# Attention logits in two row halves, softmax by pairs of tiles, and k placed in its slots by DMA

### What does this kernel compute?

```python
scale = t_emb @ w_scale
offset = t_emb @ w_offset
h = layer_norm(x) * scale + offset
q = h @ wq / jnp.sqrt(jnp.asarray(d, h.dtype))
q = q.reshape(b, l, NH, KD).transpose(0, 2, 1, 3)
k = (h @ wk).reshape(b, l, NH, KD).transpose(0, 2, 1, 3)
v = (h @ wv).reshape(b, l, NH, KD).transpose(0, 2, 1, 3)
q = rotary_pos_emb(q)
k = rotary_pos_emb(k)
logits = jnp.einsum('bhik,bhjk->bhij', q, k)
a = jax.nn.softmax(logits, axis=-1)
y = jnp.einsum('bhij,bhjv->bhiv', a, v)
y = y.transpose(0, 2, 1, 3).reshape(b, l, d)
x = x + y @ wo
h2 = layer_norm(x, mlp_ln_scale)
h2 = jax.nn.gelu(h2 @ w1) @ w2
return x + h2
```

### Which lines change?

- The features of q and k are reordered by the host, so that heads 0 to 7 lie in partitions 0 to 63 and heads 8 to 15 in partitions 64 to 127; within a half, the head is the partition number modulo 8. The rotation tables are repeated to fit.
- k_spread has 8 slots instead of 16. It is cleared once by GpSimd (each of its two buffers), and in every step eight transfers issued by SyncE copy every eighth partition of kT into its slot. The masked copies of ScalarE and GpSimd are gone, and so is the mask.
- The logits of a batch are two matmuls, one for each half of the partitions, each 256 columns wide. Two tiles form a pair in one PSUM tensor of 1024 columns, the place of the two buffers of 512.
- Maximum, subtraction, exp and transposition each work on a pair: 1024 columns at a time, twice per step.
- The order of the work in the bodies of VectorE, ScalarE and TensorE is changed to fit, and the loops over the middle steps are unrolled.

```diff
-ACT_HEADS = 7
-
-
-def build(nc, x, cond, w_scale, w_offset, wqk, wv, wo, ln_scale, w1, w2, rope, head_mask, identity, out):
+GROUPS = 2
+SLOTS = HEADS // GROUPS
+ROWS = P // GROUPS
+PAIRS = ST // 2
+PAIR_COLS = 2 * HEADS * SEQ
+HALF_ROWS = ROWS // 2
...
-        k_spread = [sb(f"k_spread{u}", [P, HEADS, ST_TOKENS]) for u in range(2)]
+        k_spread = [sb(f"k_spread{u}", [P, SLOTS, ST_TOKENS]) for u in range(2)]
...
-        neg_max = [sb(f"neg_max{u}", [P, HEADS]) for u in range(2)]
-        shifted = [sb(f"shifted{u}", [P, HEADS * SEQ]) for u in range(2)]
-        expd = [sb(f"expd{u}", [P, HEADS * SEQ]) for u in range(2)]
-        eT = [sb(f"eT{u}", [P, HEADS * SEQ]) for u in range(2)]
+        neg_max = [sb(f"neg_max{u}", [P, 2 * HEADS]) for u in range(2)]
+        shifted = [sb(f"shifted{u}", [P, PAIR_COLS]) for u in range(2)]
+        expd = [sb(f"expd{u}", [P, PAIR_COLS]) for u in range(2)]
+        eT = [sb(f"eT{u}", [P, PAIR_COLS]) for u in range(2)]
...
-        bank_log = [pb(f"bank_log{u}", 512) for u in range(2)]
+        bank_log = pb("bank_log", 1024)
...
+            def place_k(m, u, reuse):
+
+                sp.wait_ge(s_kT, m + 1)
+                if reuse:
+                    sp.wait_ge(s_log, PAIRS * (m - 1))
+                for j in range(SLOTS):
+                    sp.dma_start(k_spread[u][j:P:SLOTS, j, :], kT[j:P:SLOTS, :]).then_inc(s_spread, 16)
+
+            sp.wait_ge(s_kzero, 1)
+            place_k(0, 0, False)
+            sp.wait_ge(s_kzero, 2)
+            place_k(1, 1, False)
+            for m in range(2, STEPS):
+                place_k(m, m % 2, True)
+            for g in range(STEPS):
...
-            rope_n = ST * 2 * HEADS
-            rope_src = bank_qk[:, :].rearrange("p (n d) -> p n d", d=HEAD_DIM)
+            rope_n = ST * 2 * GROUPS
+            rope_src = bank_qk[:, :].rearrange("p (n d) -> p n d", d=ROWS)
 
             def rotate_cos(m):
 
                 dve.wait_ge(s_qk, m + 1)
                 dve.wait_ge(s_rot, m)
-                nc.vector.tensor_tensor(rope_a[:, :].rearrange("p (n d) -> p n d", d=HEAD_DIM), rope_src,
-                                        rope_sb[:, 0:1, :].to_broadcast([P, rope_n, HEAD_DIM]), ALU.mult)
+                nc.vector.tensor_tensor(rope_a[:, :].rearrange("p (n d) -> p n d", d=ROWS), rope_src,
+                                        rope_sb[:, 0:1, :].to_broadcast([P, rope_n, ROWS]), ALU.mult)
 
             def rotate_sin(m):
 
-                b = rope_b[:, :].rearrange("p (n d) -> p n d", d=HEAD_DIM)
-                nc.vector.tensor_tensor(b[:, :, 0:HALF], rope_src[:, :, HALF:HEAD_DIM],
-                                        rope_sb[:, 1:2, 0:HALF].to_broadcast([P, rope_n, HALF]), ALU.mult)
-                nc.vector.tensor_tensor(b[:, :, HALF:HEAD_DIM], rope_src[:, :, 0:HALF],
-                                        rope_sb[:, 1:2, HALF:HEAD_DIM].to_broadcast([P, rope_n, HALF]),
+                b = rope_b[:, :].rearrange("p (n d) -> p n d", d=ROWS)
+                nc.vector.tensor_tensor(b[:, :, 0:HALF_ROWS], rope_src[:, :, HALF_ROWS:ROWS],
+                                        rope_sb[:, 1:2, 0:HALF_ROWS].to_broadcast([P, rope_n, HALF_ROWS]), ALU.mult)
+                nc.vector.tensor_tensor(b[:, :, HALF_ROWS:ROWS], rope_src[:, :, 0:HALF_ROWS],
+                                        rope_sb[:, 1:2, HALF_ROWS:ROWS].to_broadcast([P, rope_n, HALF_ROWS]),
                                         ALU.mult).then_inc(s_rope, 1)
 
-            def shift(m, t):
-
-                src = bank_log[t % 2][:, :].rearrange("p (h k) -> p h k", k=SEQ)
-                dve.wait_ge(s_log, ST * m + t + 1)
-                nc.vector.tensor_reduce(neg_max[t % 2][:, :], src, axis=AX_X, op=ALU.max,
+            def shift(m, pair):
+
+                n = PAIRS * m + pair
+                src = bank_log[:, :].rearrange("p (h k) -> p h k", k=SEQ)
+                dve.wait_ge(s_log, n + 1)
+                nc.vector.tensor_reduce(neg_max[pair][:, :], src, axis=AX_X, op=ALU.max,
                                         negate=True).then_inc(s_max, 1)
-                if t >= 2:
-                    dve.wait_ge(s_exp, ST * m + t - 1)
-                else:
-                    dve.wait_ge(s_exp, ST * m)
-                dve.wait_ge(s_max, ST * m + t + 1)
-                nc.vector.tensor_tensor(shifted[t % 2][:, :].rearrange("p (h k) -> p h k", k=SEQ), src,
-                                        neg_max[t % 2][:, :].unsqueeze(2).to_broadcast([P, HEADS, SEQ]),
+                if not (isinstance(m, int) and n == 0):
+                    dve.wait_ge(s_exp, n - 1)
+                dve.wait_ge(s_max, n + 1)
+                nc.vector.tensor_tensor(shifted[pair][:, :].rearrange("p (h k) -> p h k", k=SEQ), src,
+                                        neg_max[pair][:, :].unsqueeze(2).to_broadcast([P, 2 * HEADS, SEQ]),
                                         ALU.add).then_inc(s_shift, 1)
 
-            def transpose_exp(m, t):
-
-                dve.wait_ge(s_exp, ST * m + t + 1)
-                if t >= 2:
-                    dve.wait_ge(s_pv, ST * m + t - 1)
-                else:
-                    dve.wait_ge(s_pv, ST * m)
-                nc.vector.transpose(eT[t % 2][:, :], expd[t % 2][:, :]).then_inc(s_eT, 1)
+            def transpose_exp(m, pair):
+
+                n = PAIRS * m + pair
+                dve.wait_ge(s_exp, n + 1)
+                if not (isinstance(m, int) and n == 0):
+                    dve.wait_ge(s_pv, ST * m + 2 * pair - 2)
+                nc.vector.transpose(eT[pair][:, :], expd[pair][:, :]).then_inc(s_eT, 1)
...
             def body(m, behind, ahead2, ahead3):
                 shift(m, 0)
-                transpose_exp(m, 0)
-                shift(m, 1)
                 if behind:
                     divide(m - 1, 1)
                     transpose_y(m - 1)
-                transpose_exp(m, 1)
-                shift(m, 2)
+                transpose_exp(m, 0)
+                shift(m, 1)
                 if ahead3:
                     modulate(m + 3)
+                transpose_exp(m, 1)
+                divide(m, 0)
+                if behind:
+                    residual(m - 1)
                 if ahead2:
                     rotate_cos(m + 2)
-                transpose_exp(m, 2)
-                shift(m, 3)
-                if ahead2:
                     rotate_sin(m + 2)
-                if behind:
-                    residual(m - 1)
-                divide(m, 0)
-                transpose_exp(m, 3)
-
...
 
-            def spread(m, u, reuse):
-                pool.wait_ge(s_kT, m + 1)
...
             def body(m, u, reuse, ahead2, ahead3):
                 rotate_add(m + 1)
-                spread(m + 1, 1 - u, reuse)
...
             rotate_add(0)
+            nc.gpsimd.memset(k_spread[0][:, :, :], 0.0).then_inc(s_kzero, 1)
             x_inv_sigma(3, 5, 3)
-            pool.wait_ge(s_attn_w, 80)
             add_offset(1, 1, False)
-            spread(0, 0, False)
             add_offset(2, 0, True)
             rotate_add(1)
+            nc.gpsimd.memset(k_spread[1][:, :, :], 0.0).then_inc(s_kzero, 1)
             x_inv_sigma(5, STEPS, 4)
-            spread(1, 1, False)
             add_offset(3, 1, True)
-            with pool.Fori(0, 2) as i:
-                for u in range(2):
-                    body(2 * i + 1 + u, 1 - u, True, True, True)
+            for m in range(1, STEPS - 3):
+                body(m, m % 2, True, True, True)
...
             def evict_qkT(m, u, reuse):
                 act.wait_ge(s_qkT, m + 1)
                 if reuse:
-                    act.wait_ge(s_log, ST * (m - 1))
+                    act.wait_ge(s_log, PAIRS * (m - 1))
                 nc.scalar.activation(qT[u][:, :], bank_qk[:, 0:512], ACT.Copy,
                                      scale=float(DIM) ** -0.5).then_inc(s_qT, 1)
-                act.wait_ge(s_spread_p, m)
-                act.wait_ge(s_spread_a, m)
+                act.wait_ge(s_spread, 16 * SLOTS * m)
                 nc.scalar.activation(kT[:, :], bank_qk[:, 512:1024], ACT.Copy).then_inc(s_kT, 1)
 
-            def spread(m, u, first, last_head):
-                if first == 0:
-                    act.wait_ge(s_kT, m + 1)
-                for h in range(first, last_head):
-                    last = nc.scalar.activation(k_spread[u][:, h, :], kT[:, :], ACT.Copy,
-                                                scale=mask_sb[:, h:h + 1])
-                if last_head == ACT_HEADS:
-                    last.then_inc(s_spread_a, 1)
-
-            def exponentiate(m, t):
-                act.wait_ge(s_shift, ST * m + t + 1)
-                if t >= 2:
-                    act.wait_ge(s_eT, ST * m + t - 1)
-                else:
-                    act.wait_ge(s_eT, ST * m)
-                nc.scalar.activation(expd[t % 2][:, :], shifted[t % 2][:, :], ACT.Exp).then_inc(s_exp, 1)
+            def exponentiate(m, pair):
```

(155 more changed lines are left out.)

### What did one profiled run look like?

One profiled execution on the slowest core, in us unless ns is written; L12 is line 12 of the kernel. 1 busy time (PEld: TensorE's weight loads), 2 busy tenths in 40 slices (PEclk: granted clock), 3 DMA queues, 4 the chain that ended last, 5 costly groups with the idle time before them and its releaser, 6 DMA issues.

```text
span 231.1 us, 5153 instructions
## 1 busy us (share of the span) xinstructions
PE 168.1 (73%) x1925; PEld 110.4 (48%) x1925; DVE 143.8 (62%) x362; ACT 118.4 (51%) x210; POOL 99.5 (43%) x118
## 2 busy tenths in 40 slices
PE   0472774876778959769876638522789999999993
PEld 0262642534435537355443323321337668866793
DVE  2448864898987979898899866865631442151111
ACT  2206746939949579498394791210444533354220
POOL 8018899946659458484594730002212221120000
PEclk9997589979997999988999956955579999999999
DMA  5770000000000000000000000000000110111103
GB/s 127 209 212 1 0 0 3 0 4 0 4 0 4 3 0 0 0 0 0 0 3 0 4 0 3 3 0 1 0 0 3 45 45 0 48 45 45 39 6 91
DMA packets 7793, 5.49 MB, mean 24 GB/s; under 512 B 736, under 2 KB 6752, under 8 KB 7776
## 3 DMA queue, kind: packets, MB, share of 16 engines
q1 hardware_dynamic: 7776, 5.26, 8.3%
HBM read 3.16 MB, written 2.10 MB: 23 GB/s over the span
## 4 chain that ended last, share of the span: by engine, by line
PE 37%; DVE 18%; POOL 15%; issue 12%; ACT 9%; DMA 4%; SPq 2%; DVEq 0%; ACTq 0%; POOLq 0%
PE bank_pv L762 12%; PE bank_qk L753 7%; POOL k_spread L463 7%; PE bank_log L753 6%; POOL qk_rot L454 5%; DMA x_sb<-x_in 4%; ACT k_spread L538 4%; DVE eT L275 4%; PE bank_log L655 3%; DVE neg_max L257 3%; DVE shifted L264 3%; ACT v_diag L519 2%; PE bank_qk L640 2%; PE bank_pv L677 2%; PE bank_t L746 2%
## 5 line engine op out<-in xcount | busy, mean ns | idle before, releaser
L655 PE MATMUL bank_log<-k_spread,qT 128*32 128x512 f32 x256 | 37.5, 658 | 13.9 <-ACT k_spread L538 7.7
L463 POOL TENSOR_SCALAR k_spread<-kT,mask_sb 128x512 f32<-128x512 f32 x64 | 43.1, 700 | 0.0
L549 ACT ACTIVATE expd<-shifted 128x512 f32<-128x512 f32 x32 | 20.0, 626 | 38.0 <-DVE shifted L264 34.2
L538 ACT ACTIVATE k_spread<-kT,mask_sb 128x512 f32<-128x512 f32 x56 | 35.7, 708 | 0.0
L275 DVE STREAM_TRANSPOSE eT<-expd 128x512 f32<-128x512 f32 x32 | 22.4, 699 | 12.7 <-PE bank_pv L677 6.5
L762 PE MATMUL bank_pv<-w_sb,gelu 128*128 128x128 f32 x256 | 29.7, 275 | 0.0
L762 PEld LDWEIGHTS bank_pv<-w_sb,gelu 128*128 128x128 f32 x256 | 29.2, 192 | 0.5 <-issue 0.5
L398 DVE TENSOR_TENSOR x_sb<-bank_pv,x_sb 128x512 f32 (+1 forms) x8 | 5.5, 692 | 37.8 <-PE bank_pv L762 37.8
L436 POOL TENSOR_TENSOR veps<-mv,eps_sb 128x4 f32<-128x4 f32 x8 | 1.6, 205 | 59.1 <-DVE mv L378 59.1
L677 PEld LDWEIGHTS bank_pv<-v_diag,eT 128*32 128x32 f32 x1024 | 14.7, 118 | 23.5 <-issue 15.5
L454 POOL TENSOR_TENSOR qk_rot<-rope_a,rope_b 128x1024 f32<-128x1024 f32 x8 | 18.9, 2362 | 15.6 <-DVE rope_b L249 15.6
(11 more groups left out here) (55 smaller groups left out, 235.7 us busy)
## 6 DMA issues: line engine op xcount, KB each, us to landing
block_out<-x_sb SPq DMA_DIRECT2D x8, 256.0 KB, 2.3
w_sb<-w_in SPq DMA_DIRECT2D x2, 256.0 KB, 6.8
x_sb<-x_in SPq DMA_DIRECT2D x1, 256.0 KB, 2.8
wqk_sb<-wqk_in SPq DMA_DIRECT2D x1, 128.0 KB, 2.4
ident<-identity_in SPq DMA_DIRECT2D x1, 64.0 KB, 2.4
cond_sb<-cond_in SPq DMA_DIRECT2D x1, 64.0 KB, 2.3
wsc_sb<-w_scale_in SPq DMA_DIRECT2D x1, 64.0 KB, 2.2
wof_sb<-w_offset_in SPq DMA_DIRECT2D x1, 64.0 KB, 2.7
```

The lines of the kernel that those rows point to most:

```text
L463: last = nc.gpsimd.tensor_scalar(k_spread[u][:, h, :], kT[:, :], mask_sb[:, h:h + 1], 0.0, ALU.mult, ALU.add)
L538: last = nc.scalar.activation(k_spread[u][:, h, :], kT[:, :], ACT.Copy, scale=mask_sb[:, h:h + 1])
L655: last = nc.tensor.matmul(bank_log[t % 2][SEQ * b:SEQ * (b + 1), :], qT[u][:, c:c + SEQ], k_spread[u][:, :, c:c + SEQ], start=True, stop=True)
```

### How fast was the old version?

| | |
|---|---|
| time, median of three runs | 232.54 us (232.21 to 232.81) |
| span of the profiled execution | 231.1 us |
| TensorE matmul busy | 168.1 us (73%) |
| VectorE busy | 143.8 us (62%) |
| ScalarE busy | 118.4 us (51%) |
| GpSimd busy | 99.5 us (43%) |
| chain that ended last, by engine | PE 37%, DVE 18%, POOL 15%, issue 12%, ACT 9%, DMA 4% |

### Faster or slower?

The edit cost 3.1% of the run time.

The changed kernel takes 238.87 us (median, 238.58 to 242.85) against 232.38 us, 6.5 us slower. The ratio on record is 1.0307 (95% interval 1.025 to 1.0364); it leaves out the run of 242.85 us, which fell into a slower state of the chip. The profiled executions span 236.5 us after and 231.1 us before.

What follows compares the result with a forecast made beforehand. The prediction took attention to be bound by a chain mostly over VectorE, with k's way beside it. Steps of 15.0 us (+2.5 us in all) and a slower start (+2 us) led to 237 us, between 228 and 245.

Steps and rivals of the forecast that it cites:

- Direction and time: Whole kernel: 237 us, between 228 and 245; chances 0.62 slower, 0.30 faster, 0.08 within 0.3%.
- The way through k's transposes, evictions and transfers: Attention steps: kT evicted at 8.4 us, k ready near 14.0 us, its logits near 15.1 us.
- The step: Each attention step: 15.0 us, 0.4 more than before, for six to seven steps, +2.5 us.
- The eviction of kT: Within a step: two transpose groups (1.8 us together) end at 7.1 us, evictions of qT and kT at 8.4 us.
- from there to the logits: Eight transfers from 8.4 us, 0.43 us per issue, landing some 2.3 us behind; k ready near 14.0 us.
- The base: Attention step of the kernel before: 14.6 us between evictions of kT.
- VectorE's saving: VectorE's six operations per step made wider: 0.1 to 0.18 us saved each, some 0.8 us a step, mostly given back.
- fewer tiles to turn to while exp runs: VectorE in each step: one shared logits buffer leaves fewer tiles during exp, so most of the 0.8 us is given back.
- The start: Before the steps: GpSimd clears 4096 columns in about 3.5 us, ahead of hT for the second projection; +2 us.
- The other side: Attention steps: fast transfers, parallel row halves, VectorE's 13.8 us step; 227 us with a lossless start; chance of faster 0.30.

### Why was the prediction right?

The main cause of the slowdown is that k is placed by eight transfers issued one behind another. In a middle step their issues take 4.9 to 5.4 us and the last of them lands 1.9 us after its issue, so that the logits of the next step start 6.3 to 6.8 us after kT is evicted, when the other engines have little left to do; VectorE waits 1.4 to 2.2 us for them at the head of each middle step. With masked copies in place of the transfers (eight multiplications a step on GpSimd and ScalarE), and all else left as changed, the kernel took 229.3 us instead of 238.9, a ratio to the kernel before of 0.9855 (0.9803 to 0.9908). The rest of the change, halves, pairs and order together, is thus worth some 3 us, and the transfers cost 9.6 against such copies. With half of them left out it took 225.5 us; with each split in two, 281.0 us in a single run, and sixteen issues then took 9.6 to 10.0 us.

- **Direction and time.** Forecast 237 us, slower; measured 238.9 us. The way through k's transposes, evictions and transfers was forecast as what ends a step, and it is. That the total came within 2 us is luck: the steps lost far more than forecast, and gains that were not forecast hid nearly half of it.
- **The step.** Forecast 15.0 us, 0.4 more than before; measured 16.9 in the four middle steps against 15.2, 1.8 more. Two terms were too small, as one middle step of 17.1 us shows. The eviction of kT was put 8.4 us behind the first maximum, and it ended 9.2 us behind it, since the two groups of transposes ran at half the clock: 3.0 us of TensorE instead of 1.8. And from there to the logits 5.6 us were forecast, eight issues of 0.43 us and 2.3 us until the last has landed; it took 6.7, since the issues went out every 0.66 us there and the last landed 1.9 us behind its own. The 0.43 us was the duration of one issue; even the first loads went out only every 0.47 us. The base was too small as well: 14.6 us was one of the two shorter of the four middle steps before, which ran at a granted clock of 0.99 and 1.00; the two longer, 15.5 and 15.8 us, ran at 0.89.
- **The clock.** The forecast took TensorE's durations from stretches at full clock. In the changed kernel TensorE stands idle three times a step, and the granted clock falls to 0.50, the lower of its two levels (1.2 GHz), for the transposes, the product with v and the output projection behind them. With TensorE kept busy by idle transposes the clock was 0.99 over the middle steps instead of 0.80, and the kernel took 236.2 us: 2.65 us of the loss. With the masked copies the clock was 0.83 and kT was evicted hardly sooner, 8.8 to 9.2 us behind the first maximum, so the fall is there without the transfers too. No kernel undid both, so this share and that of the transfers are not to be added. The Trainium skill says in "TensorE: Matmul & The Clock Gate", Part 1, that the default state of the clock is throttled and activity releases it; the granted clock in the middle steps, 0.80 with the idle stretches and 0.99 with them filled, agrees.
- **VectorE's saving.** Forecast 0.8 us a step, from the durations of the operations. These do sum to 0.84 us less, but the records of neighbouring operations overlap, and VectorE's busy time fell by only 0.45 us a step (from 53.1 to 51.3 us in four). Against it stands the wait of the transposes for exp, 2.0 us a step, where in the kernel before the transposes waited 0.9 us a step, for the product with v. It was forecast as a mechanism (fewer tiles to turn to while exp runs, and a second exp that stands behind the evictions), and it is there again with the copies (1.9 us a step) and with four transfers (2.0 us). With TensorE kept busy it was 0.7 us a step, so a part of it, too, is the lower clock of the transposes ahead of the evictions.
- **The start.** Forecast +2 us for clearing the slots; measured +0.7 in the profiled execution, and +1.2 to +1.4 in three other kernels with the same start. The clearing did take 3.5 us and did make the second hT late by 2.8 us (26.80 against 23.96), but VectorE had stood idle for 0.95 us before the first maximum in the kernel before, and the projections of this step ran 0.7 us shorter in all.
- **What was not foreseen.** The last step fell by 2.5 us and the stretch to the end of the MLP by 1.5 us. These 3.9 us hid nearly half of the 8.9 us that the steps ahead had lost, which is why a step forecast far too short still led to nearly the right time. The last step took 15.1 us in all six kernels with pairs and halves, with copies, four, eight or sixteen transfers and with the old order alike, so its gain does not come from the way k is placed. The MLP's share is the clock: the work there is the same, but the granted clock came back to 1.00 about 10 us into it and not 13, and its first two groups of matmuls against w1 took 3.45 and 1.88 us instead of 3.78 and 3.04. With TensorE kept busy the stretch took 68.9 us, with the copies, the old order or four transfers 70.0, so this gain does not belong to the change.
- **The other side.** Named was: transfers that issue quickly, row halves side by side on TensorE, and a step set by VectorE at 13.8 us, 227 us in all. The halves do run side by side: the logits of a pair took 1.10 us, those of one tile 1.06 before. The transfers did not issue faster than those of 128 rows but slower. With half of them left out, and k of half of the heads with them, the 227 us were reached (225.5), with a step of 15.0 us and not 13.8, because of the wait for exp.
- **A reason that fell.** After the result, k's way behind normalise seemed to be a loss by itself. With the old order put back (q and k ahead of the normed x) the kernel took 239.3 us, no less than 238.9: the transfers started 2.1 us sooner, and VectorE waited instead for the transposed x and for the projection, 1.9 and 1.6 us a step.

### What carries over to other kernels?

Small transfers issued by one engine cost by their number: here 0.60 to 0.70 us each, whether of 16 rows or of 8, so eight of them in a dependent chain are some 5 us, and the last one's landing comes on top. Before work is moved from idle engines to transfers, count the chain from the producer to the last landing against the copies it replaces, here 6.3 to 6.8 us against 4.7 from the end of the eviction to the start of the logits. The busy time that this freed on engines off the critical path was worth nothing by itself: some 80 us of it went, and the kernel became slower.

The Trainium skill advises in "DMA: Bandwidth & Descriptors", in its table of what to do, that spreading transfers over several issuing engines doesn't help bandwidth and only saves issue time; issue time is what was short here. Such a split was not tried, nor was one transfer that fills several slots, so what either would give is not shown.

### What was not expected of the hardware?

- Issues of 16 rows within the core went out every 0.61 to 0.70 us, slower than the first loads of 128 rows from memory (every 0.47 us), and halving the rows hardly changed it (0.60 to 0.63 us). The landing came 1.9 us after the issue, against 2.3 to 2.8 us for the first loads of x, of the identity and of the weights of q and k. The Trainium skill gives about 2.0 us as the fixed part of a transfer, in "DMA: Bandwidth & Descriptors", section "Anatomy of one DMA", there for transfers issued from GpSimd; the 1.9 us of SyncE's transfers here are close to it.
- Matmuls over 64 partitions in the two row halves overlap: 32 instructions of 256 columns took 1.10 us for two tiles, where 8 of 512 columns over 128 partitions had taken 1.06 us for one. That is twice the columns in nearly the same time.
- No idle stretch of TensorE in the changed kernel's middle step was longer than 2.0 us, and still the granted clock fell. It was 0.50 from about 89 to about 95.5 us in the step from 84.46 to 101.52 us. It fell in an idle stretch of 1.5 us, which came behind one of 2.0 us and 1.1 us of logits, and rose with TensorE at work since 89.7 us. In that time the output projection took 2.08 us against 1.06 in the kernel before.
